# Relative attention with query and key loads spread over three quads and four raw places, and smaller root groups at the end

### What does this kernel compute?

```python
# layer 0: attention with a skewed relative term
srel = srel_skew(jnp.einsum('bhnd,hmd->bhnm', qx, ex))
qk = (jnp.einsum('bhnd,bhmd->bhnm', qx, kx) + srel) * inv_dim
atten = jax.nn.softmax(qk - mask, axis=-1)
out = jnp.einsum('bhnm,bhmd->bhnd', atten, vx).transpose(0, 2, 1, 3).reshape(b, n, d)
...
# last layer: two of eight experts, then the layer norm of the sum
hmid = jax.nn.gelu(jnp.einsum('th,ehf->tef', hn2, w1), approximate=False)
y = jnp.einsum('tef,efh->th', hmid * gates[:, :, None], w2)
return x1 + y.reshape(s, b, h)
...
x = _layernorm(x + _L1_ffn_ref(x, ...), axis=-1)
```

### What does the change do?

Queries and keys of batch t + 2 are loaded by four DMAs; before, all four are issued in quad 0 of batch t, now two in quad 0, one in quad 1 and one in quad 2. `raw` gets four places in place of three. In `route_pairs` the groups of roots end at 8, 16, 24, 32, 40, 48, 56, 60, 64 before, and at 8, 16, 24, 32, 40, 44, 48, 52, 56, 60, 62, 64 now. Groups that end at tile 40 or later (but the last) do three root steps in an iteration; before, one up to tile 48 and two in the groups to 56 and 60. Their tiles may be kept one iteration sooner after the root.

```diff
 class Heads:
-    SLOTS, AHEAD, RAWS, MV, STORES = 3, 9, 3, 32, 4
+    SLOTS, AHEAD, RAWS, MV, STORES = 3, 9, 4, 32, 4
...
-def load_heads(sp, c, heads, t, slot):
+def load_heads(engine, c, heads, t, slot, groups=range(QUAD)):
     rows = c.qk_heads[t]
-    for g in range(QUAD):
-        sp.dma_start(heads.qk[32 * g:32 * g + HD, slot, :, 1:], of_group(rows, g)).then_inc(heads.qk_in[slot], 16)
+    for g in groups:
+        engine.dma_start(heads.qk[32 * g:32 * g + HD, slot, :, 1:], of_group(rows, g)).then_inc(heads.qk_in[slot], 16)
...
-                    if quad == 0 and (t + 2 < B):
+                    if quad < 3 and t + 2 < B:
                         wait_past(sp, summed, NH * t)
-                        load_heads(sp, c, heads_in, t + 2, (t + 2) % SLOTS)
+                        load_heads(sp, c, heads_in, t + 2, (t + 2) % SLOTS, ((0, 1), (2,), (3,))[quad])
...
 def route_pairs(nc, c, ex, pairs, out):
-    ends = list(range(8, NT - 16 + 1, 8)) + [NT - 8, NT - 4, NT]
+    ends = list(range(8, NT - 24 + 1, 8)) + list(range(NT - 20, NT - 3, 4)) + [NT - 2, NT]
...
     def root_at(k, j):
-        return finished(ends[k] - 1) + 3 + j // (1 if k < len(ends) - 3 else 2 if k < len(ends) - 1 else ROOT_STEPS)
+        return finished(ends[k] - 1) + 3 + j // (1 if ends[k] < NT - 24 else 3 if ends[k] < NT else ROOT_STEPS)
...
-            soonest = max(root_at(k, ROOT_STEPS - 1) + 3, kept_at[-1] + 1 if t else 0)
+            soonest = max(root_at(k, ROOT_STEPS - 1) + (3 if ends[k] < NT - 24 else 2), kept_at[-1] + 1 if t else 0)
```

### Where does the old version spend its time?

One profiled execution on the slowest core, in us unless ns is written; L12 is line 12 of the kernel. 1 busy time (PEld: TensorE's weight loads), 2 busy tenths in 40 slices (PEclk: granted clock), 3 DMA queues, 4 the chain that ended last, 5 costly groups with the idle time before them and its releaser, 6 DMA issues. The chain is left out here.

```text
span 1971.0 us, 51107 instructions
## 1 busy us (share of the span) xinstructions
PE 1720.8 (87%) x15932; PEld 1410.7 (72%) x15932; DVE 1381.4 (70%) x5696; ACT 1368.5 (69%) x3385; POOL 978.2 (50%) x1256
## 2 busy tenths in 40 slices
PE   7799998999998998898999768898859999748994
PEld 6566665665655566788999758888748999727994
DVE  1388887887877785585432279999859888584663
ACT  3589988888888883423455458888849888515784
POOL 2133333333333333215667666666328989925755
PEclk9899999999999997999999979999979999857997
DMA  7899999999999994104566612222131212266852
GB/s 218 278 319 325 339 322 317 319 317 314 335 310 301 322 308 129 44 1 129 173 185 200 171 36 58 62 60 64 41 83 33 55 33 60 38 103 186 245 182 81
DMA packets 220349, 349.72 MB, mean 177 GB/s; under 512 B 55960, under 2 KB 167832, under 8 KB 219576
## 3 DMA queue, kind: packets, MB, share of 16 engines
q1 hardware_dynamic: 185096, 304.95, 48.9%
q0 software_dynamic: 14144, 31.16, 6.6%
q10 hardware_dynamic: 20848, 10.36, 1.8%
HBM read 160.52 MB, written 144.38 MB: 155 GB/s over the span
## 5 line engine op out<-in xcount | busy, mean ns | idle before, releaser
L184 POOL TENSOR_SCALAR_AFFINE_SELECT heads_raw_relative<-heads_raw_relative 128x508 f32<-128x508 f32 x256 | 158.8, 645 | 485.5 <-ACT heads_raw_relative L569 446.2
L575 ACT ACTIVATE attend_prob_t<-attend_turn_bank 128x384 f32<-128x384 f32 x512 | 225.3, 492 | 35.8 <-PE attend_turn_bank L493 34.5
L569 ACT COPY heads_raw_relative<-heads_rel_bank 128x768 f32<-128x768 f32 x247 | 198.0, 802 | 63.7 <-PE heads_rel_bank L464 30.9
L493 PE MATMUL attend_turn_bank<-ident,attend_score 128*128 128x128 f32 x1536 | 229.6, 285 | 5.4 <-ACT attend_prob_t L575 4.3
L493 PEld LDWEIGHTS attend_turn_bank<-ident,attend_score 128*128 128x128 f32 x1536 | 165.3, 142 | 94.4 <-ACT attend_prob_t L575 47.2
L628 DVE CUSTOM_DVE_ANT_0 attend_score<-attend_score_bank,heads_relative 128x128 f32<-128x128 f32 x512 | 146.1, 285 | 101.7 <-PE attend_score_bank L464 59.6
L631 DVE CUSTOM_DVE_ANT_0 attend_score<-attend_score_bank,heads_relative 128x256 f32<-128x256 f32 x512 | 214.5, 419 | 0.0
L637 DVE TENSOR_SCALAR attend_score<-attend_score,attend_extreme 128x256 f32<-128x256 f32 x512 | 187.5, 366 | 0.0
L579 ACT ACTIVATE attend_score<-attend_score,attend_extreme 128x128 f32<-128x128 f32 x512 | 181.7, 412 | 2.2 <-DVE attend_extreme L631 1.9
L1432 POOL DMA_INDIRECT moe_route_rows_sb<-tokens,moe_taken x154 | 145.7, 946 | 70.0 <-PE moe_route_bank L1459 41.3
L461 PE MATMUL heads_rel_bank<-heads_e,heads_qk 32*128 32x128 f32 x988 | 123.1, 325 | 52.5 <-ACT heads_raw_relative L569 32.6
(11 more groups left out here) (455 smaller groups left out, 5221.9 us busy)
## 6 DMA issues: line engine op xcount, KB each, us to landing
shear<-heads_raw_relative SPq DMA_DIRECT2D x128, 768.0 KB, 8.2
heads_relative<-shear SPq DMA_DIRECT2D x128, 768.0 KB, 6.6
duo_w_now<-moe_w SPq DMA_DIRECT2D x158, 129.0 KB
moe_route_w_now<-moe_w SPq DMA_DIRECT2D x154, 129.0 KB
expert_out<-moe_route_y ACTq DMA_DIRECT2D x38, 256.0 KB
qk_heads<-heads_qk_out SPq DMA_DIRECT2D x32, 256.0 KB, 3.9
heads_qk<-qk_heads SPq DMA_DIRECT2D x128, 64.0 KB
pair_rows<-groups SPq DMA_DIRECT2D x16, 260.0 KB, 7.5
```

The costliest lines, as they stand in the source:

```text
L184: m = nc.gpsimd.affine_select(out=future, in_=future, compare_op=ALU.is_ge, fill=-BIG, base=1 - P, pattern=[[0, QUAD], [1, P - 1]], channe ...
L493: mm = nc.tensor.transpose(bank[:, j * P:(j + 1) * P], score[:, (h - LAG) % RING, j * P:(j + 1) * P], c.ident[:, :])
L569: nc.scalar.copy(raw[:, ring, 2 * half:2 * half + 2, :], r_bank[:, :, 0:W]).then_inc(rel_moved, 1)
L575: nc.scalar.activation(prob_t[:, (h - LAG) % RING, :], bank_of(h)[:, 0:W], ACT.Exp).then_inc(exped, 1)
```

### How fast was the old version?

| what | value |
|---|---|
| median of 3 runs | 1973.78 us (1969.85 to 1980.45) |
| the profiled execution, its own time | 1972.76 us |
| its span in the profile | 1971.0 us |
| PE, DVE, ACT, POOL busy | 87%, 70%, 69%, 50% |
| `shear` writes, reads | 128 each of 768 KB, 8.2 and 6.6 us to landing |
| GpSimd's mask (L184) idle before it | 485.5 us, 446.2 of it for ACT's copy (L569) |

### What was predicted before the run?

The prediction took the DMA engines, 96% busy, to bound the attention. From 1973.8 us it took off 7 us for the attention and 7.5 us for the end, giving 1959.3 us; predicted 1959 us, range 1943 to 1970.

### Faster or slower?

Faster: a run takes 1.4% less time than it did.

The changed kernel takes 1948.84 us (median of 4 runs, 1944.25 to 1950.27) where the kernel before takes 1974.8 us (median of 4 runs). The ratio is 0.986, with a 95% interval from 0.983 to 0.989: 26 us less by the medians, 28 us by the ratio.

The account below looks back on a forecast made before the run.

Parts of the forecast that it names:

- DMA bounds the attention, so at most 4% can be won, and I take 7 us.: Attention: DMA engines 96% busy over 620 us, only 25 us idle, some of which must stay; gain 7 us.
- 71 us: Attention: ACT and DVE waits in 620 us, if both were on the path, from 30.6 and 26.5 us in 500.
- The fourth place lets ACT start a raw quad earlier.: Attention: ACT starts a raw quad one write earlier, removing waits; part of the 7 us, no size of its own.
- Shorter bursts delay the next shear write less.: Attention: shorter bursts of query and key loads remove waits; part of the 7 us, no size of its own.
- At the end, 9.1 us from the scatters, less 1 to 2 us on PE: 7.5 us.: End: last scatter starts 9.1 us earlier, root steps push PE back 1 to 2 us; net gain 7.5 us.
- tiles up to 55 would be out before the last matmuls: End: with groups of four, tiles 40 to 55 leave before the last matmuls; 56 to 63 take 9.0 us.
- the pile: End: tiles pile up behind GpSimd, 24 scatters back to back at 1.287 us, because groups of eight go late.
- The other side: Attention: loads delay a DVE-path read 0.8 us in 32 batches, 26 us; 1992 us in all; chance of slower 0.05.

Follow-up runs that it names:

- the fastest version: Changed kernel with all four loads in quad 0 behind that quad's write, and root groups of four from tile 24, two from 56: 1944.61 us, 0.982.

### Why the forecast held in time and erred in its mechanism

**The main cause.** In the kernel before, four 64 KB loads stood in SyncE's order ahead of a shear write, once per batch. They delayed its landing, and SyncE, which issues in program order, stuck at the read that needed it while the next masked quad waited to be written. It waited 252.5 us in 500 for landings. Spreading the loads alone gave 0.987 of the time (1950.16 us, against 1948.84 us for the whole change). Leaving the burst whole and only putting it behind the write gave 0.988 (1952.7 us). What stays open is the share of the 128 KB of rows of x, which stood ahead of the same write: with the four loads put ahead of the next quad's write instead, the kernel took 1964.8 us, 11 us less than before, and there PE also waited 33.9 us in 500 for queries and keys that came later. The rest of the change is the smaller root groups: 4.4 us of the last stage.

**"DMA bounds the attention, so at most 4% can be won, and I take 7 us."** This step failed. The attention gave 24.2 us in the profiles. The forecast read a busy share of 96% as a nearly full pipe. The changed kernel moved the same bytes faster at a share of 94%, and with half of each read left out the attention shrank by only 6.3 us at 77%. The engine nearest its limit after the change is PE, busy 590.85 of 620 us; that it is the bound is argued from this. Before it, no engine was the bound but a chain through SyncE's order. The trace of the kernel before held the sign of this: DVE and ACT waited 57.1 us in 500 for the shear. The forecast worked out 71 us from that and threw most of it away in favour of the share. A share near 1 and idle engines that wait for landings can stand side by side when the order of the transfers is wrong.

**"The fourth place lets ACT start a raw quad earlier."** It did, and that was worth nothing: alone it measured 1.001 (0.998 to 1.004). ACT's 30.6 us of waits went and DVE's rose from 26.5 to 48.7 us. A buffer moves a wait along the loop when the transfer that feeds the loop stays late.

**"Shorter bursts delay the next shear write less."** The right mechanism, and undersized. It carried all of the attention's gain. With the four loads cut from 64 to 2 KB the median landing of the write fell from 8.8 to 4.5 us (200 to 700 us) and the kernel took 0.983 of the time.

**"At the end, 9.1 us from the scatters, less 1 to 2 us on PE: 7.5 us."** Oversized: 4.4 us. The delay on PE was about right (the last expert matmul came 2.4 us later in the stage). The step that failed is that tiles up to 55 would be out before the last matmuls. GpSimd was in arrears from tile 29 on, issuing every 1.287 us without a pause for 43.78 us. The forecast laid the pile to groups of eight that are let go late. That held for tiles 40 to 47, before which GpSimd stood 4.30 us for ACT in the kernel before, but not for the tiles ahead of them: the roots of tiles 24 to 31 were done at 1881.59 and tile 29 was scattered at 1896.31, because ACT keeps only one tile in two iterations (1.895 us apart) up to tile 28. Tile 56 went at 1931.08, 2.8 us behind the start of the last matmul at 1928.3, where the forecast had 0.5 us. With groups of four from tile 24 on, tile 29 left no sooner (124.5 us behind the first expert matmul, against 123.8), the arrears ended before tile 60, PE ended 3.0 us later and nothing was won (1951.36 against 1952.32 us).

**The other side**, that loads near more reads hold up DVE, did not come. The cost that did come is small: PE waits 19.2 us in 500 for queries and keys that are loaded later. With the loads in one burst behind the write these waits are gone, and the kernel with it (and other root groups) took 1944.61 against 1952.32 us, with overlapping intervals.

**In time** the two errors partly cancel: 14.5 us were forecast, and medians differ by 26 us, profiled spans by 22.5 us. The measured 1948.84 us lie in the range because it reached down to 1943, 16 us under the forecast; no term of the sum gave the 24.2 us of the attention, so that part is luck. A single profile's attention is no sharper than some 8 us: with only the root groups changed it read 692.0 us against 684.4. So the 24.2 us are not exact; the run with the spread loads alone, 24 us below the kernel before by medians (1974.11 - 1950.16), bears them out, though its own profile shows 18.2 us (684.4 - 666.2).

The Trainium skill, "DMA: Bandwidth & Descriptors" (Queues, rings and completion order), says that each of the 16 DMA engines consumes a queue's descriptors in ring order, though a later one may finish its write before an earlier one. The trace is in line with it: the read that needs the write right behind four loads was issued 9.1 us after that write, where the median landing of a write in the changed kernel was 5.5 us. The Trainium skill, on the same page (Why a DMA increments its semaphore by 16 and not by 1), says that a DMA runs on the largest number of engines, up to 16, that divides the slowest dimension of both its source and its destination. By that, an estimate, a load of 8 rows into 8 partitions would use 8 of 16. No run here shows single engines, and the share of 1.03 in the 5 us behind the loads of one batch gives no sign of idle ones; why 256 KB hurt as much as they do stays open.

### What carries over to other kernels?

Where one engine issues a loop of dependent transfers, look at who waits for landings before trusting the DMA busy share, and try the order of the issues first: put the transfer that others depend on ahead of bulk loads. The issuing engine's own waits are a hint and no proof. In 500 us SyncE waited 252.5 us for landings in the slow kernel before, but also 127.3 us with the burst behind the write and 158.2 us in the fastest version. What DVE and ACT waited for the shear told them apart: 34.9 to 57.1 us in the kernels whose attention took 672.6 us or more, at most 3.4 us in those with 666.2 us or less. Before adding a buffer, ask which transfer is late; here a fourth place only passed the wait to the next consumer. For a queue that drains at the end (here 1.287 us a scatter), count back from the last item to where it first fell in arrears, and find which rule lets that item go, here a line of the schedule and not the roots.

### What was unexpected of the hardware?

- The DMA share is no capacity. From 200 to 700 us the attention ran at a share of 0.96 and 318 GB/s (before), 0.95 and 334 GB/s (after), 1.00 and 338 GB/s (burst behind the write) and 0.80 and 259 GB/s (half reads), with attentions of 684.4, 660.2, 658.4 and 653.9 us.
- Behind the four loads the rate fell at an undiminished share: in the kernel before 390 GB/s from 515 to 519 us, and 278 GB/s from 521 to 526 us; in the next batch 415 and 259 GB/s (535 to 539, 541 to 546 us). With the burst behind the write it fell too, to 195 GB/s from 510 to 515 us at a share of 1.02, and did no harm.

```profile
515.00:519.00 4.00, 3.87 (x52) 2.57 (x54) 3.53 (x21) 3.35 (x8) 1.75 (x4) 1.00 1.02 390
...
521.00:526.00 5.00, 4.87 (x72) 3.31 (x68) 4.15 (x24) 4.80 (x12) 1.24 (x2) 1.00 1.03 278
```
